# Two projections moved ahead of a layer boundary, and semaphores cleared inside the next layer, in a six-layer transformer kernel

## The chip, the cores and the metric

The kernel runs on the 8 cores of one Trainium2 chip, the same program on each with another share of the tokens. The metric is the device time of the slowest core in microseconds (us); the median of three runs is shown. Five engines of a core take part: TensorE (PE; its weight loads are PEld), VectorE (DVE), ScalarE (ACT), GpSimd (POOL) and SyncE (SP), which issues most DMAs. A "q" behind an engine's name stands for its sequencer: waits, drains, branches.

## The reference

Six layers stand one behind another, each adding to the tokens x (2 sequences of 1024 tokens, 256 features): a mixture of experts, softmax attention, the mixture again, a feed-forward layer with ternary weights, squared attention, the ternary layer again.

```python
x = x + 0.5 * _L0_ffn_ref(_layernorm(x, axis=-1), ...)
x = x + _L0_attn_ref(_layernorm(x, axis=-1), ...)
x = x + 0.5 * _L0_ffn_ref(_layernorm(x, axis=-1), ...)
x = x + 0.5 * _L1_ffn_ref(_layernorm(x, axis=-1), ...)
x = x + _L1_attn_ref(_layernorm(x, axis=-1), ...)
x = x + 0.5 * _L1_ffn_ref(_layernorm(x, axis=-1), ...)
```

In the squared attention, q and k are projections of the normalized x; each head of 16 features is normalized once more (mean and variance over the 16), and the squared scores take the place of the softmax:

```python
q = _feature_map(q, gamma, beta)      # layer norm of q * gamma + beta, over 16 features
k = _feature_map(k, gamma, beta)
attn = jnp.einsum('bqhd,bkhd->bhqk', q, k) ** 2
```

## The kernel before

Each core holds all 1024 tokens of its sequence in on-chip memory (`X`), in two halves of `CH` = 512 tokens (`NCH` = 2); 256 of them are its own, and the last two layers finish for those alone. The engines' programs are written out by hand, one function per engine inside an `nc.Block()`. A block ends with a meeting of all five engines: each drains and tells GpSimd, GpSimd releases all. In the page its instructions carry the line of the block (L589 for the experts, L872 for the ternary layer, L1751 for the attention's output, L1899 and L2015 for the two blocks of `feature_project`).

A layer runs inside `Core.layer()` (L101). When the layer's own blocks are through, `layer()` opens one more block in which SyncE clears the semaphores that the layer made (L111) and the other engines have nothing but the meeting at its end (L106). So between two layers there are two meetings, one behind the other; after the last layer too. There are six of these clearing blocks.

Inside a layer, work for the next layer is placed beside the steps of this one: `Beside` holds lists of (engine, step), and `beside.run("pe", s, pe)` issues what is placed at step s. In the first ternary layer (`ternary_ffn`, L872 on; 16 steps, `LAG` = 2) the first half of the squared layer's layer norm is placed so: TensorE turns the normalized tokens (`Norm.turn`, L452), ScalarE copies them to `x_turned`. TensorE's program there ends with the down projections of the last step (L917) and the column sums (`squares`, L906); then GpSimd takes a power (L956), VectorE adds the result to x (L990) and takes the token statistics of the second half (L159).

The squared layer begins with `feature_project` (L1899). TensorE's first block there: the projections of the first 512 tokens for the four groups of 128 features in the order m = 2, 3 (keys), 0, 1 (queries, for 256 tokens only), each into its own bank `PS[:, m, :]` (L1920); between the keys and the queries it turns the second half's normalized tokens (L452, in `norm.turn`), which VectorE makes in that block (`Norm.stats`, L415 to L423; GpSimd's power, L428; `Norm.normalize`, L438). Then the sums of squares of the four groups (L1929), the values (L1942) and the spreading of the reciprocal deviation (L1951). ScalarE takes each projection from its bank with the bias (L1966) and squared (L1967), and the square root (`deviation`, L1969); VectorE takes the reciprocal (L1993). The same then follows for the keys of the second half.

The weights `WT` of the projections are made during the second mixture layer (`FeatureWeights`), and `y_psum` tells ScalarE that a bank is filled.

## Time and profile before

| | us |
|---|---|
| median of 3 runs | 656.02 (655.05 to 656.48) |
| the profiled execution, its own time | 657.37 |
| its span, slowest core (6) | 654.5 |
| spans of all cores | 647.2 to 654.5 |
| TensorE busy | 538.2 (82%) |
| VectorE busy | 442.6 (68%) |
| ScalarE busy | 370.2 (57%) |
| GpSimd busy | 194.9 (30%) |

The profiled execution took 657.37 us for a span of 654.5, so 2.9 lie around the span; it is 1.35 above the median of the runs. Busy shares are means over six layers; the change touches the seams between the layers, so the views to read are those of a short stretch around a seam: the instructions of each engine in order of time, the sequencers' instructions of one line, and the granted clock of TensorE.
### The profile page before, as it was taken

How to read it: one execution, taken by the hardware profiler on the slowest of the kernel's cores; microseconds unless marked ns; L12 is line 12 of the kernel's file. 1: busy time of each engine (PE TensorE's matmuls, PEld its weight loads, DVE VectorE, ACT ScalarE, POOL GpSimd, SP SyncE). 2: the span in 40 equal slices, each digit the busy share in tenths (PEclk: the TensorE clock that was granted, in tenths of full speed). 3: DMA queues.
4: the chain of work that ended last, by engine and by line, in shares of the span. 5: the costliest groups of instructions: out<-in, count | busy, mean ns of one | idle time of the engine just before them, and what ended most of it. 6: DMA issues, size and time to landing. Idle time of an engine off the chain costs nothing. (4 is left out here: it accounts for less than half of the span.)

```text
span 654.5 us, 9520 instructions; the slowest of 8 cores (647.2 to 654.5 us)
## 1 busy us (share of the span) xinstructions
PE 538.2 (82%) x3310; PEld 248.3 (38%) x3310; DVE 442.6 (68%) x931; ACT 370.2 (57%) x567; POOL 194.9 (30%) x207
## 2 busy tenths in 40 slices
PE   0588879878989999999986669989689859799956
PEld 0334445532322222222232335556445435433435
DVE  3579997767769889989922357998865754362234
ACT  0656552336568888888877144544356525477624
POOL 1106774340014532132233001575035543000003
PEclk9699999789979999999999679999989989899979
DMA  8490000000000000000000000000000000000000
GB/s 233 130 271 2 1 1 2 0 25 11 9 2 10 1 1 1 2 1 1 2 1 0 1 1 2 1 2 1 1 1 0 1 3 0 0 17 1 2 1 17
DMA packets 8275, 12.36 MB, mean 19 GB/s; under 512 B 3700, under 2 KB 6324, under 8 KB 7972
## 3 DMA queue, kind: packets, MB, share of 16 engines
q1 hardware_dynamic: 7700, 11.24, 6.0%
q10 hardware_dynamic: 528, 0.52, 0.3%
q8 instruction: 26, 0.43, 0.3%
q14 instruction: 21, 0.17, 0.1%
HBM read 11.43 MB, written 0.26 MB: 18 GB/s over the span
## 5 line engine op out<-in xcount | busy, mean ns | idle before, releaser
L1499 ACT ACTIVATE pt<-banks 128x1024 f32<-128x1024 f32 x128 | 124.1, 1027 | 6.3 <-PE banks L1376 6.1
L1528 DVE TENSOR_REDUCE maxima<-banks 128x1 f32<-128x512 f32 x156 | 100.0, 682 | 11.4 <-PE banks L1363 11.1
L613 PE MATMUL banks<-x_high,w 128*128 128x512 f16 x208 | 80.8, 389 | 5.1 <-DVE moe_s L698 5.1
L613 PE MATMUL banks<-x_low,w 128*128 128x512 f16 x208 | 80.5, 387 | 0.0
L1389 PE MATMUL banks<-pt,v_aug 128*32 128x512 f32 x512 | 69.9, 618 | 9.8 <-POOL pt L1636 7.7
L1363 PE MATMUL banks<-k_stack,q_stack 48*128 48x512 f16 x206 | 65.9, 391 | 5.6 <-DVE o L1558 1.4
L635 PE MATMUL banks<-w,moe_h_halves 128*128 128x256 bf16 x416 | 56.5, 281 | 15.3 <-DVE moe_h_halves L703 12.7
L1376 PE MATMUL banks<-q_stack,k_stack 58*128 58x512 f16 x256 | 64.5, 389 | 0.7 <-ACT pt L1499 0.6
L680 ACT ACTIVATE moe_s<-banks 128x512 f32<-128x512 f32 x52 | 30.7, 595 | 45.8 <-PE banks L613 45.8
L1636 POOL TENSOR_TENSOR pt<-pt,mask_factor 128x512 f32<-128x512 f32 x32 | 40.5, 1266 | 47.9 <-ACT pt L1499 47.9
L635 PEld LDWEIGHTS banks<-w,moe_h_halves 128*128 128x128 f16 x416 | 40.1, 101 | 35.5 <-DVE moe_h_halves L703 21.2
L703 DVE TENSOR_TENSOR moe_h_halves<-moe_h,moe_h_halves 128x512 f16<-128x512 f32 x52 | 50.9, 978 | 1.4 <-ACT moe_h_halves L669 0.8
L669 ACT ACTIVATE moe_h_halves<-moe_h 128x512 f16<-128x512 f32 x52 | 32.6, 627 | 31.5 <-DVE moe_h L711 28.7
L698 DVE SCALAR_TENSOR_TENSOR moe_s<-banks,moe_scale,moe_s 128x512 f32<-128x512 f32 x52 | 38.5, 744 | 11.9 <-PE banks L613 7.8
L1458 ACT ACTIVATE positive_difference<-banks 128x512 f32<-128x512 f32 x50 | 29.1, 596 | 30.0 <-PE banks L1363 29.9
L1363 PEld LDWEIGHTS banks<-k_stack,q_stack 48*128 48x128 f16 x206 | 16.9, 94 | 66.6 <-DVE maxima L1525 23.1
L896 PE MATMUL banks<-x_high,wq_ternary 128*128 128x512 f16 (+1 forms) x96 | 34.7, 370 | 6.5 <-PEq L106 5.2
L1525 DVE CUSTOM_DVE_ANT_0 positive_difference<-banks,positive_difference 128x512 f32<-128x512 f32 x50 | 33.7, 684 | 9.2 <-PE banks L1363 8.5
L711 DVE TENSOR_TENSOR moe_h<-banks,moe_s 128x512 f32<-128x512 f32 x52 | 35.5, 682 | 3.0 <-PE banks L623 2.6
L2163 ACT ACTIVATE pt<-banks 128x512 f32<-128x512 f32 x48 | 28.3, 598 | 12.0 <-PE banks L2122 11.0
L896 PE MATMUL banks<-x_low,wq_ternary 128*128 128x512 f16 (+1 forms) x96 | 34.6, 369 | 0.0
L1619 POOL TENSOR_SCALAR max_scaled<-row_maxima 128x8 f32<-128x8 f32 x16 | 3.7, 234 | 97.9 <-DVE row_maxima L1536 97.5
(324 smaller groups left out, 962.2 us busy)
## 6 DMA issues: line engine op xcount, KB each, us to landing
w<-in_w SPq DMA_DIRECT2D x3, 832.0 KB, 9.5
w_gate_up<-in_w_gate_up SPq DMA_DIRECT2D x1, 2048.0 KB, 11.2
q_stack<-max_rows SPq DMA_DIRECT2D x128, 0.5 KB
w_proj<-in_w_proj SPq DMA_DIRECT2D x1, 1024.0 KB, 14.6
x<-in_x SPq DMA_DIRECT2D x1, 512.0 KB, 8.0
x<-in_x ACTq DMA_DIRECT2D x1, 512.0 KB, 8.5
wqk<-in_wqk SPq DMA_DIRECT2D x1, 512.0 KB, 11.4
copies<-in_copies SPq DMA_DIRECT2D x1, 512.0 KB, 6.6
```

The lines of the kernel that those rows point to most:

```text
L613: mm = pe.matmul(PS[:, bank, :], w[:, d, cols], src[:, d, n * CH:(n + 1) * CH], start=(d == 0 and q == 0), stop=(d == 1 and q == 1))
L635: mm = pe.matmul(Y[:, j, :], HP[:, b, part, j * P:(j + 1) * P], W["w2"][:, c, :], start=(c == 0 and part == 0 and j % 2 == 0), stop=(c == ...
L698: dve.scalar_tensor_tensor(out=S[:, b, :], in0=PS[:, 2 + s % 2, :], scalar=hs.scale[:, c:c + 1], in1=S[:, b, :], op0=ALU.mult, op1=ALU.mul ...
L703: dve.tensor_tensor(HP[:, s % 2, 1, :], H[:, s % 2, :], HP[:, s % 2, 0, :], ALU.subtract).then_inc(halves_ready, 1)
L711: dve.tensor_tensor(H[:, s % 2, :], PS[:, 4, :], S[:, s % RING, :], ALU.mult).then_inc(h_ready, 1)
L896: mm = pe.matmul(PS[:, bank, 0:CH], GU[:, d, cols_at(off + c * P, P)], src[:, d, n * CH:(n + 1) * CH], start=(d == 0 and q == 0), stop=(d ...
L1363: pe.matmul(take("max", a), QS[rows, p, j * P:(j + 1) * P], keys, start=True, stop=True).then_inc(a_ready, 1)
L1376: pe.matmul(PS[:, g, :], KS[rows, unit, st * P:(st + 1) * P], QS[rows, p, :], start=True, stop=True).then_inc(score_ready, 1)
L1389: mm = pe.matmul(PO[32 * g:32 * g + 32, :], VA[:, ev % NKV, st, :], PT[:, r % 2, g, :], start=(st == 0), stop=True, skip_group_check=True)
L1499: act.activation(PT[:, r % 2, heads, :], PS[:, heads, :], ACT.Exp).then_inc(exp_done, 1)
L1528: dve.tensor_reduce(M[:, p, cols_at(TPC * e + j, 1), half], PS[:, RING["max", a][0], :], X_AX, ALU.max).then_inc(max_done, 1)
L1636: pool.tensor_tensor(probs, probs, factor[:, :].unsqueeze(1).broadcast_to([P, GRP, P]), ALU.mult).then_inc(masked, 1)
```

## The change

Three things are changed.

1. `layer()` opens no clearing block any more. It keeps the layer's semaphores reserved while the next layer is built, and SyncE clears them in a block of the next layer (`clear_retired`), ahead of its own work there: before the loads of the experts' block, before the loads of `softmax_attention`, in a SyncE program of its own in the first ternary layer and in `feature_project`, and before the stores of the last layer. The last layer's semaphores are not cleared.
2. The semaphore `y_psum` is made by `FeatureWeights`, with a method `project` that holds the matmuls of L1920.
3. The first ternary layer's TensorE program gets one more call, `beside.run("pe", STEPS + LAG, pe)`, behind its last step. Placed there: the wait for the first half of `x_turned`, and the projections m = 2 and m = 3 of the first 512 tokens. In `feature_project` these two are left out.

```diff
@@ -84,7 +84,8 @@
     def __init__(self, nc):
         self.nc = nc
         self.stack = ExitStack()
-        self.used = []
+        self.used, self.retired = [], []
+        self.held, self.semaphores = ExitStack(), ExitStack()
         self.n = 0
 
     def sb(self, ctx, name, shape, dt):
@@ -93,7 +94,7 @@
 
     def sem(self, name):
         self.n += 1
-        handle = self.stack.enter_context(self.nc.semaphore(f"{name}_{self.n}"))
+        handle = self.semaphores.enter_context(self.nc.semaphore(f"{name}_{self.n}"))
         self.used.append(handle)
         return handle
 
@@ -101,16 +102,20 @@
     def layer(self):
 
         outer, self.stack, self.used = self.stack, ExitStack(), []
+        semaphores, self.semaphores = self.semaphores, ExitStack()
         with self.stack:
             yield
-            with self.nc.Block() as block:
-
-                @block.sync
-                def _(sp):
-                    for numbers in runs(handle.num for handle in self.used):
-                        sp.sem_clear(numbers)
-
-        self.stack = outer
+        assert not self.retired
+        self.held.close()
+        self.held, self.retired, self.used = self.semaphores, self.used, []
+        self.stack, self.semaphores = outer, semaphores
+
+    def clear_retired(self, sp):
+
+
+        for numbers in runs(handle.num for handle in self.retired):
+            sp.sem_clear(numbers)
+        self.retired = []
 
 
 def load_start(k, dram, X, C, L, W, raws):
@@ -590,6 +595,7 @@
 
             @block.sync
             def _(sp):
+                k.clear_retired(sp)
                 for dst, src, loaded in loads:
                     sp.dma_start(dst, src).then_inc(loaded, 16)
 
@@ -871,9 +877,15 @@
 
         with nc.Block() as block:
 
+            if out is None:
+                @block.sync
+                def _(sp):
+                    k.clear_retired(sp)
+
             if out is not None:
                 @block.sync
                 def _(sp):
+                    k.clear_retired(sp)
                     xv = out.rearrange("(i p) d -> p i d", p=P)
                     for n in range(NCH):
                         tiles = slice(n * TPC, (n + 1) * TPC)
@@ -927,6 +939,7 @@
                         if (s - LAG) % FC == FC - 1:
                             squares((s - LAG) // FC)
                     beside.run("pe", s, pe)
+                beside.run("pe", STEPS + LAG, pe)
 
             @block.scalar
             def _(act):
@@ -1655,6 +1668,7 @@
 
             @block.sync
             def _(sp):
+                k.clear_retired(sp)
                 sp.dma_start(bo[:, :], dram["bo"]).then_inc(bias_loaded, 16)
                 sp.dma_start(out.Wo[:, :, :], dram["wo"]).then_inc(out.loaded, 16)
                 stacks_done(sp, KEYS_STACKED - 1)
@@ -1818,6 +1832,12 @@
         self.centred = k.sem("centred")
         self.folded = k.sem("folded")
         self.copied = k.sem("fold_copied")
+        self.y_psum = k.sem("y_psum")
+
+    def project(self, pe, XT, m, tokens, bank):
+        for d in range(KD):
+            mm = pe.matmul(bank, self.WT[:, d, m, :], XT[:, d, tokens], start=(d == 0), stop=(d == 1))
+        mm.then_inc(self.y_psum, 1)
 
     def centre(self, dve):
         dve.wait_ge(self.k.late_loaded, 16 * self.k.n_late)
@@ -1874,7 +1894,7 @@
     with ExitStack() as ctx:
         Wv, GS, SP, epsq, CP, seen = (L[name] for name in (
             "wv1", "group_sum", "group_spread", "eps", "copies", "seen"))
-        WT, BT = weights.WT, weights.BT
+        BT = weights.BT
         q_zeroed = k.sem("q_zeroed")
         ones_set = k.sem("v_ones_set")
         YF = k.sb(ctx, "y", [P, 4, CH], F32)
@@ -1882,7 +1902,7 @@
         HL = k.sb(ctx, "y_parts", [P, NCH, 4, 2, CH], F16)
         SD = k.sb(ctx, "deviation", [GR, 2, CH], F32)
         RS = spare[0:GR, 0:2 * CH].rearrange("p (a n) -> p a n", a=2)
-        y_psum = k.sem("y_psum")
+        y_psum = weights.y_psum
         y_ready = k.sem("y_ready")
         sq_ready = k.sem("sq_ready")
         var_psum = k.sem("var_psum")
@@ -1898,6 +1918,10 @@
         norm.banks = (PS[:, 5, :], PS[:, 6, :])
         with nc.Block() as block:
 
+            @block.sync
+            def _(sp):
+                k.clear_retired(sp)
+
             @block.gpsimd
             def _(pool):
                 norm.rstd(pool, NCH - 1)
@@ -1916,10 +1940,8 @@
                         if n:
                             pe.wait_ge(sq_ready, place[n - 1, m] + 1)
                         w = width(m)
-                        for d in range(KD):
-                            mm = pe.matmul(PS[:, m, 0:w], WT[:, d, m, :], XT[:, d, n * CH:n * CH + w],
-                                           start=(d == 0), stop=(d == 1))
-                        mm.then_inc(y_psum, 1)
+                        if n or m in blocks[2:]:
+                            weights.project(pe, XT, m, cols_at(n * CH, w), PS[:, m, 0:w])
 
                     if n:
                         pe.wait_ge(sd_ready, n)
@@ -2335,6 +2357,9 @@
         beside = Beside()
         for_ffn.place(beside, 1, 0)
         for_squared.place(beside, 0, FC + 1)
+        beside.add("pe", NCH * FC + 2, lambda pe: for_squared.wait(pe, 0))
+        for m in (2, 3):
+            beside.add("pe", NCH * FC + 2, lambda pe, m=m: feature_weights.project(pe, XT, m, slice(0, CH), PS[:, m, :]))
         with k.layer():
             ternary_ffn(k, X, PS, XH, XL, WQ, C, fs, for_ffn, for_squared.stat_done, beside, None, NCH, CH)
         with k.layer():
```

On TensorE, around the end of the first ternary layer's program and the start of `feature_project`, there stood before (wqk_t are the projections' weights, ff_ss the sums that end the ternary layer; a branch row is the way into or out of a block):

```order
L452 MATMUL banks<-identf,ln_squared_xn 128x128 x4
L917 MATMUL banks<-wq_ternary,ff_h_halves 128x256 x16
L906 MATMUL banks<-ones,ff_ss 128x1 x4
L872 UNCONDITIONAL_BRANCH
L1909 UNCONDITIONAL_BRANCH
L1920 MATMUL banks<-x_turned,wqk_t 128x512 x4
L452 MATMUL banks<-identf,ln_squared_xn 128x128 x8
L1920 MATMUL banks<-x_turned,wqk_t 128x256 x4
```

and now, on the same engine in the same place:

```order
L457 MATMUL banks<-identf,ln_squared_xn 128x128 x4
L929 MATMUL banks<-wq_ternary,ff_h_halves 128x256 x16
L918 MATMUL banks<-ones,ff_ss 128x1 x4
L1839 MATMUL banks<-x_turned,wqk_t 128x512 x4
L878 UNCONDITIONAL_BRANCH
L1933 UNCONDITIONAL_BRANCH
L457 MATMUL banks<-identf,ln_squared_xn 128x128 x8
L1839 MATMUL banks<-x_turned,wqk_t 128x256 x4
```

The four calls with 512 columns now stand ahead of the meeting; the squared layer's block starts with the eight transposes.

On SyncE, from the end of the first mixture layer (its block ends with the first row) to the loads of the softmax layer, there stood before (ISA is a clear of a range of semaphores):

```order
L589 UNCONDITIONAL_BRANCH
L108 UNCONDITIONAL_BRANCH
L111 ISA
L106 UNCONDITIONAL_BRANCH
L1656 UNCONDITIONAL_BRANCH
L1658 DMA bo<-in_bo 128x256
L1659 DMA wo<-in_wo 128x512
```

and now:

```order
L594 UNCONDITIONAL_BRANCH
L1669 UNCONDITIONAL_BRANCH
L117 ISA
L1672 DMA bo<-in_bo 128x256
L1673 DMA wo<-in_wo 128x512
```

The clear has moved behind the branch into the softmax layer's block, ahead of its loads; the block of L106 is gone.

## Rows read from the trace of the kernel before

**Rows 1.** Spans and mean granted clock of two cores; core 6 is the slowest.

```profile
core 0: 650.4 us, clock 0.954
core 6: 654.5 us, clock 0.939
```

**Rows 2.** Lines L106, L111, core 6: count, ns min/median/max, first and last start.

```profile
L106 POOLq EVENT_SEMAPHORE  x12: 17/17/17, 137.7 to 654.4; - x12
...
L111 SPq EVENT_SEMAPHORE_RANGE_CLEAR  x8: 38/65/101, 137.6 to 654.2; - x8
```

**Rows 3.** TensorE's release at three seams: layer's last block, then clearing block.

```profile
L1751 PEldq EVENT_SEMAPHORE  x1: 51/51/51, 379.8 to 379.8; - x1
...
L106 PEldq EVENT_SEMAPHORE  x1: 51/51/51, 380.5 to 380.5; - x1
...
L872 PEldq EVENT_SEMAPHORE  x1: 51/51/51, 534.0 to 534.0; - x1
...
L106 PEldq EVENT_SEMAPHORE  x1: 51/51/51, 534.4 to 534.4; - x1
...
L872 PEldq EVENT_SEMAPHORE  x1: 51/51/51, 654.1 to 654.1; - x1
...
L106 PEldq EVENT_SEMAPHORE  x1: 51/51/51, 654.5 to 654.5; - x1
```

**Rows 4.** Time line, TensorE, core 6: start, us, what, [idle before <-releaser].

```profile
528.32 1.02 PE L906 MATMUL banks<-ones,ff_ss 128*128 128x1 f32 x8
534.54 6.73 PE L1920 MATMUL banks<-x_turned,wqk_t 128*128 128x512 f32 x8 [5.20 <-PEq L106]
541.11 1.04 PE L452 MATMUL banks<-identf,ln_squared_xn 128*128 128x128 f32 x8
541.98 1.89 PE L1920 MATMUL banks<-x_turned,wqk_t 128*128 128x256 f32 x8
543.80 2.77 PE L1929 MATMUL banks<-y_sq,group_sum 128*32 128x512 f32 x8
```

**Rows 5.** Time line, VectorE, core 6.

```profile
532.37 1.40 DVE L159 BATCH_NORM_STATS2 token_stats<-x 128x6 f32<-128x256 f32 x4
534.54 0.17 DVE L415 TENSOR_TENSOR ln_squared_w<-token_stats 128x4 f32<-128x4 f32 x1 [0.77 <-PEq L106]
...
536.52 1.38 DVE L438 TENSOR_SCALAR ln_squared_xn<-x,ln_squared_w,ln_squared_w 128x256 f32<-128x256 f32 x4 [1.12 <-POOL ln_squared_w L428]
547.32 3.34 DVE L1993 RECIPROCAL w<-deviation 32x512 f32<-32x512 f32 x1 [9.42 <-ACT deviation L1969]
```

**Rows 6.** Time line, ScalarE, core 6.

```profile
538.33 0.69 ACT L1966 ACTIVATE y<-banks,beta_t 128x512 f32<-128x512 f32 x1 [11.54 <-PE banks L1920]
...
545.03 1.28 ACT L1969 ACT_TABLE_LOAD   x1
546.61 0.68 ACT L1969 ACTIVATE deviation<-banks,eps 32x512 f32<-32x512 f32 x1 [0.30 <-PE banks L1929]
```

**Rows 7.** Stretches, core 6: stretch, us, PE PEld DVE ACT POOL busy, PEclk, DMA.

```profile
530.50:533.90 3.40, 0.00 (x0) 0.00 (x0) 3.06 (x8) 0.00 (x0) 0.14 (x1) 1.00 0.00 0
533.90:537.30 3.40, 2.76 (x4) 1.24 (x5) 1.57 (x10) 0.00 (x0) 1.01 (x1) 0.50 0.01 2
537.30:540.70 3.40, 3.40 (x6) 1.33 (x5) 0.60 (x2) 1.27 (x2) 2.74 (x1) 0.50 0.02 5
540.70:544.10 3.40, 3.40 (x19) 2.46 (x18) 0.00 (x0) 2.79 (x6) 3.40 (x3) 1.00 0.00 0
...
475.80:479.30 3.50, 3.28 (x8) 1.16 (x9) 0.00 (x0) 0.60 (x1) 0.00 (x0) 0.51 0.00 0
```

**Rows 8.** Time line, TensorE: last layer's start, core 0; first ternary layer's, core 6.

```profile
631.50 0.37 PE L896 MATMUL banks<-x_high,wq_ternary 128*128 128x256 f16 x1 [1.68 <-PEq L106]
...
634.38 0.27 PE L896 MATMUL banks<-x_high,wq_ternary 128*128 128x256 f16 x1
...
476.02 0.59 PE L896 MATMUL banks<-x_high,wq_ternary 128*128 128x512 f16 x1 [3.57 <-PEq L106]
```

## The prediction

> **What bounds the kernel now.** I read the spans of the cores first [rows 1]: core 6 sets the span at 654.5 us, core 0 ends 4.1 us earlier at a higher mean clock (0.954 against 0.939). So a core's time hangs on how long TensorE runs at its lower level, 1.2 GHz, and every term below has to be read against the granted clock. Then I read the sequencers' rows of the clearing block [rows 2]: GpSimd's x12 are two for each meeting, so there are six such blocks, from 137.7 to 654.4 us, and eight clears of 38 to 101 ns. Third, TensorE's release at a seam, once by the layer's own block and once by the clearing block [rows 3]; the difference of the two starts is what the clearing block adds. Last, the time lines of the three engines from 528 to 548 us [rows 4 to 6] and the clock there [rows 7].
>
> What they show at the seam between the ternary and the squared layer: TensorE ends its sums at 528.32 + 1.02 = 529.34 and is idle for 5.20 us, until the clearing block lets it go [rows 4]. VectorE is the one everybody waits for: its token statistics end at 532.37 + 1.40 = 533.77, the meeting follows, and its next row starts at 534.54 [rows 5]. TensorE then runs the two projections of the keys in 6.57 us (534.54 to 541.11), at the lower level [rows 4, 7]; the normalized tokens that it turns next were ready at 536.52 + 1.38 = 537.90 [rows 5]. Thus from 537.9 to 541.1 the transposes wait for the projections, not for VectorE. Behind them come transposes, projections of the queries and sums of squares, 541.11 to 546.57, and the deviation at 546.61 waits for these [rows 4, 6]; the reciprocal follows at 547.32 [rows 5].
>
> **The clearing blocks.** Each removed block gives its engines back what lies between the two releases: 380.5 - 379.8 = 0.7, 534.4 - 534.0 = 0.4, 654.5 - 654.1 = 0.4 us [rows 3]. The seams at 137, 475 and 634 us I take at 0.4, 0.4 and 0.3 as estimates, since they hold the same instructions as the three shown. The clears themselves move: one or two of at most 0.10 us each [rows 2], on SyncE. In the softmax layer they stand ahead of two loads that nothing needs before the layer's end; in the ternary, mixture and squared layers SyncE has nothing else to do; in the last layer it waits for VectorE's additions anyway. If that cover were gone, it would cost 0.1 to 0.2 us a layer. Nobody waits for a clear except through the meeting at the block's end, tens of microseconds later. Cost zero. Against the 0.7: part of it may be a late instruction of GpSimd that then shows in the next block, so its bound from below is 0.3.
>
> The three first blocks give 0.4 + 0.7 + 0.4 = 1.5 us of earlier start for the ternary layer. That start, 476.02, lies in a low stretch (clock 0.51 from 475.8 to 479.3) [rows 7, 8]. Where a start is moved forward inside a low stretch whose end stays put, the extra time does half the work. So 1.5 is worth between 0.75 and 1.5; I take **1.1**. The fourth block, **0.4**, moves VectorE's chain 1:1.
>
> **The two projections.** Moved are eight of the rows of L1920 with their weight loads; no DMA, no copy, no wait on another engine except for the first half of the turned tokens, which TensorE's own last steps of the ternary layer lie behind. Each row takes 0.82 us at the lower level (6.57 / 8) and half at full level, so 3.3 us. They start at 529.34, behind matmuls at full level (the clock is still 1.00 from 530.5 to 533.9 with TensorE idle, [rows 7]), and end near 532.6, ahead of VectorE's 533.77. The meeting doesn't wait for them: cost zero, cover 1.1 us. If they ran at the lower level they would end at 535.9 and hold the meeting by 2.1 us. ScalarE's first pair (538.33 before, [rows 6]) can start with the block and is off the path.
>
> What is late next: TensorE waits for the normalized tokens, 537.90 less 0.4 = 537.5. From there it has 546.57 - 541.11 = 5.46 us of work at full level (those rows ran at 1.00, [rows 7], or nearly). But it has been idle from 532.6 to 537.5, 4.9 us, where it was idle 5.20 us before and came back at the lower level. So it will again be at 1.2 GHz. How long? After 534.54 full level came back at 540.7, 6.2 us later; after 476.02 it came at 479.3, 3.3 us later; after 631.50 on core 0 a row still takes 0.37 us and at 634.38 it takes 0.27, 2.9 us later [rows 7, 8]. With a low stretch of S us the end lies at 537.5 + S/2 + 5.46: for S = 3.3, 544.6, which is 2.0 ahead of 546.57, of which 0.4 are the meeting: the projections are worth 1.6. For S = 6.2, 546.1, and they are worth 0.1. In other words, before the change the projections did the slow part under the cover of VectorE's chain, now the transposes and queries do it in the open. Bounds from outside: no low stretch, 543.0 and 3.2 us; low throughout, 548.4 and 2.3 us lost. I take **1.0**, nearer the short stretch: two of the three restarts shown are short, but the long one is this very place.
>
> The Trainium skill, TensorE: Matmul & The Clock Gate, Part 4 (PE-mode transpose), says that the full clock does not engage for transposes, as they don't count as TensorE's activity in the same way. The new block starts with eight transposes where the old one started with plain matmuls; by that rule the stretch would be the long one and the 1.0 would be 0.1. No row here separates transposes after an idle time from the idle time itself.
>
> **The sum.** Ahead at the fifth seam: 1.1 + 0.4 + 1.0 + 0.3 = 2.8 us. The last layer also starts in a low stretch (core 0: 631.50 to 634.3, [rows 8]), so again this is worth between 1.4 and 2.8; I take 2.1. The sixth block, 0.4, lies behind everything and counts in full. **2.5 us** in all: 657.4 - 2.5 = 654.9 for an execution like the profiled one, which was 1.35 above the median; against the median, 656.0 - 2.5 = **653.5**. With all terms low (0.75 + 0.4 + 0.1 + 0.3 = 1.55, halved 0.8, + 0.4) it is 1.2, 654.8; with all high (1.5 + 0.4 + 1.6 + 0.3 + 0.4) 4.2, 651.8.
>
> **The rivals.**
> - *The long low stretch.* The squared layer's restart stays at 1.2 GHz for some 6 us, so the projections buy 0.1. Then 1.1 + 0.4 + 0.1 + 0.3 = 1.9, three quarters of it 1.4, + 0.4 = 1.8: **654.2**. For it: the same place had 6.2 us before [rows 7]. Against: the two other restarts had full level back within 3.3 us [rows 7, 8]. Chance 0.23. The skill's rule above would make it the case.
> - *The blocks' time is not given back.* The release after the layer's own block is followed by fetching the next block's instructions; the clearing block may have hidden it, and only the last one (0.4) and the projections (1.0, three quarters of it) count: 1.2, **654.8**. Against: VectorE's first row starts 0.1 us behind the release of 534.4 [rows 3, 5], so nothing is being fetched then, though it may have been during the clearing block. Chance 0.12.
> - *Luck with the clock.* A start that moves 1 to 3 us can drop a whole low stretch in the squared or last layer. A stretch of 3.4 us costs 1.7: 2.5 + 1.7 = 4.2, **651.8**. For it: cores 0 and 6 differ by 4.1 us [rows 1] with the same program. Chance 0.12.
> - *Slower: the cold start.* Without the projections as warm-up, the first half of the squared layer runs low throughout. The point from which it decides: 537.5 + S/2 + 5.46 passes the old 546.57 at S = 7.2 us, 1.0 more than the longest seen. If S covers all of it, the end is 548.4, 1.8 later; and the second half, which runs the same kinds of rows, is taken to catch one more stretch like that of 475.8 to 479.3, at half of 3.4, 1.7. That is 3.5; less 1.1, 0.3 and 0.4 from the other seams, 1.7 slower: **657.7**. For it: the clock was low for 6.2 us already. Against: in both short restarts steady matmuls brought it back within 3.3 us. Chance 0.05.
>
> **How the numbers follow.** The forecast itself has chance 0.48. About 0.2% (1.3 us) is what a measurement of this kernel can tell from no change, so faster means below 654.7 and slower above 657.3. The forecast's own range, 651.8 to 654.8, is nearly all faster (0.46); of the long stretch 0.16 is, of the second rival 0.03, of the third all 0.12: faster 0.77, slower 0.05, the same the remaining 0.18. The range of 8 in 10 reaches from 651.2, a little under the third rival, to 655.4, which takes in the first two with half a microsecond for the spread of runs (655.05 to 656.48 before).
>
> **What would show it right or wrong.** No row with the line of a clearing block; one release per seam, and VectorE idle for about 0.4 us at the seam instead of 0.77. Eight rows of the projections directly behind the sums of L906's successor, 0.41 us each, ended before VectorE's statistics. TensorE idle for about 4.9 us, then eight transposes at the moment the normalized tokens are ready, at half clock; the deviation 0.5 to 2 us closer to the statistics' end than the 12.8 us from 533.77 to 546.61 of before. The forecast is wrong if the meeting comes later than the statistics, or if the deviation does not come closer at all; and if the distance shrinks but the span doesn't, the gain went into a low stretch behind it.

## The result

The changed kernel takes 654.19 us, the median of seven runs, where the kernel before takes 656.02. The ratio is 0.9971 (95% interval 0.9959 to 0.9984): 0.29% faster, 1.9 us. Forecast were 653.5 and a gain of 2.5. Some executions fall in a slower state, in which the cores of one die run at a lower clock (one of the change's seven took 667.07); the ratios go by the other executions alone, the medians by all.

The profiled execution of the change took 654.19 us; its slowest core is core 5.

First the span and the mean granted clock of that core:

```profile
core 5: 652.4 us, clock 0.941
```

The sequencers' rows of the change. The first three are TensorE's releases (count, ns, first and last start), the last is SyncE's clears:

```profile
L594 PEldq EVENT_SEMAPHORE  x1: 51/51/51, 475.7 to 475.7; - x1
L878 PEldq EVENT_SEMAPHORE  x1: 51/51/51, 533.9 to 533.9; - x1
L878 PEldq EVENT_SEMAPHORE  x1: 51/51/51, 652.3 to 652.3; - x1
...
L117 SPq EVENT_SEMAPHORE_RANGE_CLEAR  x6: 33/72/99, 137.0 to 633.3; - x6
```

One release stands at each seam where there were two [rows 3], and the clears, at most 99 ns each, have moved into the layers. Now the time line of TensorE on core 5 of the change, from the end of the ternary layer:

```profile
528.23 1.05 PE L918 MATMUL banks<-ones,ff_ss 128*128 128x1 f32 x8 [0.17 <-POOL ff_ss L980]
529.14 3.68 PE L1839 MATMUL banks<-x_turned,wqk_t 128*128 128x512 f32 x8
537.45 1.70 PE L457 MATMUL banks<-identf,ln_squared_xn 128*128 128x128 f32 x8 [4.63 <-DVE ln_squared_xn L443]
538.94 3.01 PE L1839 MATMUL banks<-x_turned,wqk_t 128*128 128x256 f32 x8
541.88 2.77 PE L1951 MATMUL banks<-y_sq,group_sum 128*32 128x512 f32 x8
...
552.70 6.45 PE L1839 MATMUL banks<-x_turned,wqk_t 128*128 128x512 f32 x8
```

VectorE and ScalarE there:

```profile
532.30 1.41 DVE L164 BATCH_NORM_STATS2 token_stats<-x 128x6 f32<-128x256 f32 x4
534.03 0.17 DVE L420 TENSOR_TENSOR ln_squared_w<-token_stats 128x4 f32<-128x4 f32 x1 [0.32 <-PEq L878]
...
544.69 0.68 ACT L1991 ACTIVATE deviation<-banks,eps 32x512 f32<-32x512 f32 x1 [0.56 <-PE banks L1951]
...
561.59 0.68 ACT L1991 ACTIVATE deviation<-banks,eps 32x512 f32<-32x512 f32 x1 [1.14 <-PE banks L1951]
```

And the stretches of that core (busy time of PE, PEld, DVE, ACT, POOL, then the granted clock):

```profile
537.80:541.20 3.40, 3.40 (x13) 2.95 (x12) 0.00 (x0) 1.50 (x3) 3.40 (x2) 0.50 0.03 5
541.20:544.60 3.40, 3.40 (x13) 1.14 (x11) 0.00 (x0) 2.65 (x5) 3.26 (x2) 1.00 0.00 0
551.40:554.80 3.40, 3.31 (x6) 1.57 (x6) 2.72 (x7) 1.46 (x3) 0.00 (x0) 0.51 0.00 0
554.80:558.30 3.50, 3.50 (x5) 1.44 (x5) 0.00 (x0) 1.27 (x2) 0.00 (x0) 0.51 0.00 0
558.30:561.70 3.40, 3.02 (x7) 0.51 (x7) 0.00 (x0) 1.38 (x3) 0.00 (x0) 1.00 0.00 0
```

What the reader is to see: the eight projections start behind the sums, end at 529.14 + 3.68 = 532.82 and lie under VectorE's statistics, which end at 533.71. VectorE's idle time at the seam is 0.32 us where it was 0.77 [rows 5]. TensorE is idle until the normalized tokens come (537.45) and restarts at 1.2 GHz: the eight transposes take 1.70 us, where they took 1.04 [rows 4]. The deviation starts 10.98 us behind the statistics' end; before it was 12.84 [rows 5, 6]. So far everything is as forecast. The rows below show the other half of the story. The keys' projections of the second half of the tokens, at 552.70, take 6.45 us, for TensorE is at 1.2 GHz from 551.4 to 558.3. Before, the same rows took 5.40, and only one stretch of 3.4 us was low; the kernel before, core 6, TensorE's row and three stretches:

```profile
554.10 5.40 PE L1920 MATMUL banks<-x_turned,wqk_t 128*128 128x512 f32 x8
```

```profile
550.90:554.30 3.40, 3.31 (x9) 1.26 (x9) 2.26 (x5) 1.26 (x2) 0.00 (x0) 1.00 0.00 0
554.30:557.80 3.50, 3.50 (x5) 1.44 (x5) 1.75 (x5) 0.93 (x3) 0.00 (x0) 0.51 0.00 0
557.80:561.20 3.40, 3.02 (x7) 0.66 (x6) 0.00 (x0) 2.44 (x4) 0.00 (x0) 1.00 0.00 0
```

One core could be chance, so each kernel's trace was cut at four events of every core, and the means over the eight cores stand below, in us. *Statistics*: from the start to the end of the last statistics row ahead of the squared layer. *First*: from there to the first `deviation`. *Second*: from the first `deviation` to the second. *Rest*: from there to the end. *Low*: TensorE's time at 1.2 GHz behind the statistics, idle or not. The experiments of the next section stand in the same table.

| kernel | statistics | first | second | rest | end | low |
|---|---|---|---|---|---|---|
| before | 532.4 | 12.74 | 15.33 | 90.6 | 651.0 | 23.5 |
| the change | 531.1 | 11.15 | 16.90 | 90.9 | 650.0 | 27.6 |
| e1 clears only | 530.8 | 11.32 | 16.86 | 90.8 | 649.8 | 26.8 |
| e2 projections only | 533.1 | 12.39 | 15.49 | 92.6 | 653.6 | 29.3 |
| e3 filler | 530.6 | 9.30 | 14.69 | 91.1 | 645.7 | 17.1 |
| e4 blocks doubled | 535.4 | 11.82 | 16.76 | 93.0 | 657.0 | 32.8 |
| e5 filler, unmoved | 530.9 | 9.33 | 14.48 | 91.3 | 645.9 | 17.4 |
| e6 reordered | 530.2 | 6.16 | 14.48 | 91.5 | 642.4 | 18.2 |
| e7 reordered, padded | 530.9 | 6.44 | 13.44 | 91.7 | 642.5 | 14.3 |
| e8 filler, padded | 529.2 | 9.89 | 13.44 | 91.7 | 644.1 | 13.9 |
| e9 more filler | 529.9 | 6.54 | 13.44 | 88.1 | 638.0 | 3.3 |
| e10 as e7, unmoved | 531.0 | 9.60 | 13.44 | 91.9 | 646.0 | 15.9 |

(The end is a mean over cores; the time of a run is that of the slowest core and 1.7 to 2.9 us around its span.) From the statistics to the end the change takes 118.9 us, and before it was 118.7. The first half gained 1.6 us, the second lost 1.6, and the low time rose from 23.5 to 27.6 us. What is left at the end of the trace on the mean of the cores, 1.0 us, was gained ahead of the statistics (1.3, of which the rest loses 0.3). On the slowest cores, 6 before and 5 now, it is otherwise: their statistics end at 533.77 and 533.71, and 1.8 of the 2.1 us between their spans lie in the rest, where core 6 of before was low for 18.2 us (12.7 on its other seven cores) and core 5 of the change for 15.6.

### The profile page after: what moved, and what is told of

Same layout as the page of the kernel before. It is cut to its first block and busy times, and to the rows that moved or that the text cites. A ratio compares the mean times of both kernels' runs of the same rounds, so it can differ in the third digit from the quotient of the medians.

```text
span 652.4 us, 9452 instructions; the slowest of 8 cores (647.6 to 652.4 us)
## 1 busy us (share of the span) xinstructions
PE 539.0 (83%) x3310; PEld 246.9 (38%) x3310; DVE 441.7 (68%) x931; ACT 370.7 (57%) x567; POOL 195.5 (30%) x207
## 5 line engine op out<-in xcount | busy, mean ns | idle before, releaser
L1541 DVE TENSOR_REDUCE maxima<-banks 128x1 f32<-128x512 f32 x156 | 100.1, 682 | 12.6 <-PE banks L1376 12.3
L1376 PEld LDWEIGHTS banks<-k_stack,q_stack 48*128 48x128 f16 x206 | 17.1, 94 | 68.9 <-DVE maxima L1541 25.4
```

The costliest lines, as they stand in the source:

```text
L1376: pe.matmul(take("max", a), QS[rows, p, j * P:(j + 1) * P], keys, start=True, stop=True).then_inc(a_ready, 1)
L1541: dve.tensor_reduce(M[:, p, cols_at(TPC * e + j, 1), half], PS[:, RING["max", a][0], :], X_AX, ALU.max).then_inc(max_done, 1)
```

## The experiments

All ran with the kernel before as their companion on the same chip. Each ratio is against it, with its 95% interval. The expectations call the theories by letters. A: the move's 1.6 us in the first half are real, and are lost again in the second. C: with TensorE kept busy the unmoved projections end when the normalized tokens are ready, so the move is worth nothing in this order of the program. D: the low stretch between the two deviations follows the matmuls whose operands fill only 32 rows. E: the move becomes worth something once nothing behind it waits for the normalized tokens. The rest is said in the expectations themselves.

**e1: the clears alone.** The change without its third part, the projections at their old place:

```diff
-                        if n or m in blocks[2:]:
-                            weights.project(pe, XT, m, cols_at(n * CH, w), PS[:, m, 0:w])
+                        weights.project(pe, XT, m, cols_at(n * CH, w), PS[:, m, 0:w])
...
-        beside.add("pe", NCH * FC + 2, lambda pe: for_squared.wait(pe, 0))
-        for m in (2, 3):
-            beside.add("pe", NCH * FC + 2, lambda pe, m=m: feature_weights.project(pe, XT, m, slice(0, CH), PS[:, m, :]))
```

> Clearing blocks removed as in the change, the projections left in the squared layer. Theory A (the trace of the change read seam by seam: the 1.6 us that the projections win in the squared layer's first half are lost again in its second half and behind it, so the six clearing blocks carry the whole gain): 1.5 to 2.3 us faster than before, the same as the change itself within 0.5; from the end of the token statistics to the first deviation 12.4 us, from there to the second 15.3 us, as before. Theory B (as predicted: the projections are worth 1.0 us at the end): 0.8 to 1.2 us faster than before.

Measured: 655.03 against 656.42 us, ratio 0.9978 (0.9966 to 0.9989). By the ratio that is 1.4 us, in neither theory's range (1.5 to 2.3, 0.8 to 1.2). In the table its first and second half are those of the change within 0.2 us, 11.32 and 16.86, and not the 12.4 and 15.3 of theory A. TensorE in e1, core 7:

```profile
535.01 5.51 PE L1839 MATMUL banks<-x_turned,wqk_t 128*128 128x512 f32 x8 [4.75 <-PEq L878]
540.36 1.04 PE L457 MATMUL banks<-identf,ln_squared_xn 128*128 128x128 f32 x8
...
553.87 6.33 PE L1839 MATMUL banks<-x_turned,wqk_t 128*128 128x512 f32 x8
```

The projections stand behind the meeting as before, but take 5.51 us in place of 6.73 [rows 4], since full level came back while they ran; and the second half has the same 6.33 as the change has 6.45. So "1.6 won, 1.6 lost" is not the signature of the move: removing the blocks does it alone, by putting the restart at another place against TensorE's low stretches. Theory A falls.

**e2: the projections alone.** The kernel before with parts 2 and 3 of the change, its clearing blocks kept:

```diff
+                beside.run("pe", STEPS + LAG, pe)
...
+        beside.add("pe", NCH * FC + 2, lambda pe: for_squared.wait(pe, 0))
+        for m in (2, 3):
+            beside.add("pe", NCH * FC + 2, lambda pe, m=m: feature_weights.project(pe, XT, m, slice(0, CH), PS[:, m, :]))
```

> The two projections moved as in the change, the six clearing blocks kept. Theory A: no change against before, within 0.5 us; the first deviation comes 11 to 11.5 us after the statistics instead of 12.8, but the second deviation 16.5 to 17 us after the first instead of 15.3, with TensorE at 1.2 GHz for 6.8 us in that stretch instead of 3.4. Theory B: 0.8 to 1.2 us faster than before, and the distance from the first to the second deviation stays 15.3.

Measured: 657.54 against 656.42 us, ratio 1.0015 (1.0003 to 1.0027), a little slower. TensorE in e2, core 0, and two stretches of it:

```profile
530.28 3.68 PE L1826 MATMUL banks<-x_turned,wqk_t 128*128 128x512 f32 x8
539.03 1.97 PE L452 MATMUL banks<-identf,ln_squared_xn 128*128 128x128 f32 x8 [5.07 <-DVE ln_squared_xn L438]
540.79 3.62 PE L1826 MATMUL banks<-x_turned,wqk_t 128*128 128x256 f32 x8
```

```profile
538.10:541.50 3.40, 2.47 (x10) 2.38 (x11) 0.87 (x3) 1.06 (x2) 2.47 (x1) 0.50 0.02 5
541.50:544.90 3.40, 3.40 (x8) 1.92 (x8) 0.00 (x0) 1.42 (x5) 3.40 (x3) 0.50 0.00 0
```

The projections are hidden here too (530.28 + 3.68 = 533.96), but TensorE then stays low from 538.1 to 544.9, 5.9 us of it behind the first transpose. That is the long low stretch of the first rival, and by the prediction's formula, with S = 5.9, the move is worth 0.3 us. The table says 12.39 against 12.74: seven cores have 12.6 and one, with a short stretch, 11.1 (and 16.6 in the second half, as theory A had it for all). So alone the move buys 0.2 us on seven cores of eight, and the rest of the kernel is 2.0 us longer; the low time behind the statistics grows by 5.8. Between e1 and the change it buys 11.32 - 11.15 = 0.17.

The spans of the executions that the ratios go by say the same. The mean over cores and executions is 651.8 us for the kernel before (19 executions beside e1 and e2), 649.6 for e1 (10), 649.6 for the change (6) and 652.8 for e2 (10). The kernel before had 651.1 to 651.8 on the three chips that it ran on, so the equality of e1 and the change holds to some 0.7 us; their ratios, 0.9978 and 0.9971, have overlapping intervals. That the move adds anything to the clearing blocks' gain isn't shown; alone it costs 1.0 us.

**e3: TensorE kept busy.** The change with 4 matmuls behind the moved projections and 15 ahead of the transposes. These fillers multiply what lies in memory, and nobody reads their results; all that is computed otherwise stays:

```diff
+def fill(pe, bank, XH, WQ, count):
+    for _ in range(count):
+        pe.matmul(bank, WQ[:, 0, 0:P], XH[:, 0, 0:CH], start=True, stop=True)
...
+                            fill(pe, PS[:, 0, :], XH, WQ, 15)
                             for d in range(KD):
...
+        beside.add("pe", NCH * FC + 2, lambda pe: fill(pe, PS[:, 0, :], XH, WQ, 4))
```

> The change with 4 filler matmuls of 512 columns behind the moved projections and 15 ahead of the transposes, whose results nobody reads, so that TensorE is idle for less than 1 us around the meeting. Theory A (the idle time of 4.6 us puts TensorE at 1.2 GHz for the transposes and what follows): full level through the first half, the first deviation 9.5 to 10 us after the statistics instead of 11.0 to 11.4. If the second half then still holds two low stretches the end is the same as the change within 0.7 us; if it holds one, 1.5 to 2.5 us faster than the change. Rival (TensorE's clock is not what the first half waits for): the deviation stays at 11 us after the statistics, and the end is the same.

Measured: 652.14 against 656.42 us, ratio 0.9929 (0.9914 to 0.9944). TensorE in e3, core 7:

```profile
534.12 1.03 PE L1881 MATMUL banks<-x_high,wq_ternary 128*128 128x512 f16 x4
535.49 3.40 PE L1881 MATMUL banks<-x_high,wq_ternary 128*128 128x512 f16 x15 [0.35 <-PEq L878]
538.92 1.09 PE L457 MATMUL banks<-identf,ln_squared_xn 128*128 128x128 f32 x8
```

The transposes run at full level (1.09 us) and the first half takes 9.30 us on every core: 1.85 less than in the change, which is the S/2 of the prediction's formula for S = 3.7. It is a little below the 9.5 to 10 expected, and by the ratios the gain over the change is 2.8 us, above the 1.5 to 2.5. The fillers don't hold the transposes up: VectorE's normalized tokens are ready at 537.48 + 1.39 = 538.87, when they end.

**e4: each clearing block twice.** The kernel before with a second block of the same kind:

```diff
+            with self.nc.Block() as block:
+
+                @block.sync
+                def _(sp):
+                    sp.sem_clear(runs([self.used[0].num])[0])
```

> The kernel before with a second clearing block behind each of the six (it clears one semaphore once more). If a block costs what lies between the two releases, 0.3 to 0.45 us each and all on the path: 1.9 to 2.6 us slower than before; with the starts inside low stretches counting half: 1.3 to 1.9 slower. Rival (a block hides behind the fetching of the next block's instructions, or most of its time is): under 0.6 us slower.

Measured: 660.80 against 656.42 us, ratio 1.0070 (1.0057 to 1.0083), 4.6 us more, far above both ranges expected (1.3 to 2.6) and the rival's 0.6. TensorE's three releases at the fourth seam, core 7:

```profile
L878 PEldq EVENT_SEMAPHORE  x1: 51/51/51, 536.8 to 536.8; - x1
...
L106 PEldq EVENT_SEMAPHORE  x1: 51/51/51, 537.1 to 537.1; - x1
...
L113 PEldq EVENT_SEMAPHORE  x1: 51/51/51, 537.4 to 537.4; - x1
```

From the second to the third release the added block takes 0.3 us here, and 0.32, 0.33, 0.55, 0.32, 0.32, 0.33 us at the six seams of core 0: 2.2 us. The other 2.4 of the 4.6 are no instruction of the blocks: the low time behind the statistics is 32.8 us against 23.5. That fits an added block costing its length and what the shifted restarts lose to the clock, but no run separates the two. By their length alone, blocks like these six would give 2.2 us when removed (in the kernel before the two releases lie 0.33 to 0.68 apart on core 6, 2.5 us in all); the change shows 1.9 in all.

**e5: e1 with filler, projections unmoved.** All 19 fillers of e3 stand at the end of the ternary layer's program, where the change has the projections:

```diff
+        beside.add("pe", NCH * FC + 2, lambda pe: fill(pe, PS[:, 0, :], XH, WQ, 19))
```

> Clearing blocks removed, projections left in the squared layer, and 19 filler matmuls in the place where the change put them. Theory C (what the move is worth hangs on the clock alone: at full level the two projections take 3.3 us and fit between the meeting and the normalized tokens, which come 3.4 us after it): the first deviation 9.3 us after the statistics, as in the run with the projections moved and fillers, and the end within 0.7 us of that run. Rival (the move frees 3 us on TensorE that the chain needs): the deviation 11 us or more after the statistics, 2 to 3 us slower than that run.

Measured: 650.39 against 655.17 us, ratio 0.9924 (0.9911 to 0.9937), the same as e3's. TensorE in e5, core 6:

```profile
528.54 4.26 PE L1881 MATMUL banks<-x_high,wq_ternary 128*128 128x512 f16 x19
533.43 3.67 PE L1839 MATMUL banks<-x_turned,wqk_t 128*128 128x512 f32 x8 [0.63 <-PEq L878]
536.94 1.04 PE L457 MATMUL banks<-identf,ln_squared_xn 128*128 128x128 f32 x8
```

At full level the unmoved projections take 3.5 us and end where the normalized tokens come; the first half is 9.33 against e3's 9.30. With the clock out of the way, the move buys nothing: the projections fill a gap in which TensorE had to wait anyway. Theory C stands. Between the deviations the cores are split: 15.33 us on five cores of e3 and four of e5, 13.63 on the others.

**e6: another order in `feature_project`.** The change, with the queries' projections and the keys' sums of squares ahead of the transposes, ScalarE's copies of the turned tokens behind the square root, and the wait for these copies only ahead of the second half of the values:

```diff
                     for m in blocks:
-                        if n == 0 and m == blocks[2]:
-                            for d in range(KD):
-                                norm.turn(pe, NCH - 1, d)
...
                     for m in blocks:
+                        if n == 0 and m == blocks[2]:
+                            for d in range(KD):
+                                norm.turn(pe, NCH - 1, d)
                         pe.wait_ge(sq_ready, place[n, m] + 1)
...
-                    if n == 0:
-                        norm.wait(pe, NCH - 1)
                     for i in range(2):
+                        if n == 0 and i == 1:
+                            norm.wait(pe, NCH - 1)
```

> The change, and besides: the projections of the queries and the sums of squares of the keys stand ahead of the transposes on TensorE, the copies of the transposed tokens behind the square root on ScalarE, and the wait for them only ahead of the second half of the values. Theory C (the chain to the deviation needs no token of the second half, it only stood behind them in the program; and TensorE has work while VectorE normalizes): the first deviation 5.5 to 6.5 us after the statistics instead of 11 to 11.4, no low stretch before it, and 3 to 6 us faster than the change at the end. Rival (something behind it bounds the first half, the values or the ones that GpSimd sets): the deviation comes early but the first spread still 15 us after the statistics, and the end is within 1 us of the change.

Measured: 649.08 against 655.17 us, ratio 0.9909 (0.9894 to 0.9924). The first half falls from 11.15 to 6.16 us on the mean of the cores.

**e7: e6 with the spreading over 128 rows.** The spreading of the reciprocal deviation multiplies 32 rows; here its weights and the reciprocal have 96 more rows of zeros, which GpSimd sets beside VectorE's normalization, so that the same sums are made over 128 rows:

```diff
-        RS = spare[0:GR, 0:2 * CH].rearrange("p (a n) -> p a n", a=2)
+        RS = spare[:, 0:2 * CH].rearrange("p (a n) -> p a n", a=2)
...
+                pool.memset(RS[:, :, :], 0.0).then_inc(padded, 1)
...
-    group_spread = np.zeros((4 * P // HD, 4, P), np.float32)
+    group_spread = np.zeros((P, 4, P), np.float32)
```

> As e6_reorder, and the spreading of the reciprocals (L1973 of the change) is a matmul over 128 rows, 96 of them zeros, instead of 32. The work and the moving columns are the same; GpSimd sets 1024 columns to zero beside other work. Theory D (TensorE falls to 1.2 GHz in the second half because the spreads over 32 rows ahead of it do not keep it up): no low stretch between the two deviations, the distance 13.6 us instead of 15.3 or 16.9, and 1 to 3 us faster than e6_reorder. Rival (the half microsecond of idle ahead of the spreads does it): the low stretches and the time are those of e6_reorder.

Measured: 646.86 against 655.17 us, ratio 0.9875 (0.9862 to 0.9888). Four stretches: first of e6, core 6, behind its spreading over 32 rows (542.9 to 546.4), then of e7, core 5, behind the one over 128 (544.1 to 547.6):

```profile
547.00:550.40 3.40, 3.40 (x5) 1.34 (x5) 1.23 (x4) 1.26 (x3) 0.00 (x0) 0.52 0.00 0
550.40:553.80 3.40, 3.02 (x7) 0.48 (x6) 0.00 (x0) 1.68 (x3) 0.00 (x0) 1.00 0.00 0
```

```profile
547.00:550.40 3.40, 3.40 (x9) 1.69 (x10) 2.45 (x6) 2.39 (x5) 0.00 (x0) 1.00 0.00 0
550.40:553.80 3.40, 3.02 (x8) 0.71 (x7) 0.00 (x0) 1.81 (x4) 0.00 (x0) 1.00 0.00 0
```

The stretch behind the spreading is at 1.2 GHz in e6 and at full level in e7. In e6 the cores are split, four with 13.63 us between the deviations and four with 15.33; in e7 all eight have 13.44. The idle time ahead of the spreading is 0.42 us on core 5 of both, so the rival falls. Over all kernels with fillers or the new order, a low stretch lies between the deviations on 13 of 24 cores without the padding (e3, e5, e6) and on none of 32 with it (e7 to e10). That holds for theory D in these kernels; the kernel before and the change weren't run with the padding. What it is worth at the end is less clear: the mean over cores and executions is 642.9 us for e6 and 642.8 for e7, and only the slowest core's, 647.3 against 645.1, shows the 2.2 us by which the ratios differ.

**e8: e3 with the same padding**, nothing else changed.

> As e3_filler, with the spreads padded to 128 rows. Theory D: the five cores of e3_filler that had a low stretch of 3.4 us between the deviations have none, and all show 13.6 us there: 0 to 1.5 us faster than e3_filler. Rival: 15.3 us on most cores as before.

Measured: 650.68 against 655.17 us, ratio 0.9923 (0.9909 to 0.9938), against e3's 0.9929. The deviations come to 13.44 us apart on all cores, which is 1.25 better than e3, but the first half grows by 0.6 (9.30 to 9.89) and the rest by 0.5. Both together are 1.1 of the 1.25. The 0.6 are the padding's own: VectorE's normalization takes 1.98 us beside GpSimd's zeros, where it took 1.39 in e3. Core 2 of e8:

```profile
532.98 0.95 POOL L1934 MEMSET w<- 128x1024 f32 x1
533.06 1.98 DVE L443 TENSOR_SCALAR ln_squared_xn<-x,ln_squared_w,ln_squared_w 128x256 f32<-128x256 f32 x4 [1.12 <-POOL ln_squared_w L433]
```

e7 and e10 have the same 1.97, e6 has 1.38; it is most likely also the 0.28 us that e7's first half lost against e6. No run sets the zeros at another place. Where the rest lost its 0.5 isn't settled by these runs.

**e9: e7 with fillers at three seams**: 14 at the end of the second mixture layer's TensorE program, 11 behind the last spreading, 15 ahead of the transposes and 6 behind them in the squared layer's output.

```diff
+            if warm:
+                fill(pe, PS[:, 7, :], *warm, 15)
             if norm is not None:
...
+            if warm:
+                fill(pe, PS[:, 7, :], *warm, 6)
...
+                fill(pe, PS[:, 0, :], XH, WQ, 11)
...
+            beside.add("pe", NCH * JC + LEAD + 1, lambda pe: fill(pe, PS[:, 0, :], XH, WQ, 14))
```

> As e7_reorder_pad, with fillers in three more places where TensorE waits between layers or blocks: 14 at the end of the second mixture layer, 11 at the end of the squared layer's first block, 15 and 6 around the transposes at the end of the squared attention. Theory C (each restart after an idle time of 2 us or more costs 1.5 to 3.4 us at 1.2 GHz, and fillers avoid it): no low stretch at the start of the ternary layer (1.7 us), one less in the squared layer's second block (up to 1 us, since ScalarE and VectorE are nearly as busy there), none at the start of the last layer (1.3 us): 2.5 to 4.5 us faster than e7_reorder_pad. Rival (these stretches lie beside work of the other engines): under 1 us faster, or slower where fillers stand in the way.

Measured: 641.66 against 655.64 us, ratio 0.9787 (0.9769 to 0.9806): the best version made, 2.1% faster than before. By the ratios that is 5.8 us better than e7, more than the 2.5 to 4.5 expected; the means of the traces' ends are 4.5 apart. The low time behind the statistics falls from 14.3 us (e7) to 3.3, and the rest from 91.7 to 88.1. The slowest core's span and clock, and TensorE's fillers between two blocks of the squared layer, core 0:

```profile
core 0: 641.1 us, clock 0.957
```

```profile
559.01 2.54 PE L1885 MATMUL banks<-x_high,wq_ternary 128*128 128x512 f16 x11
561.84 0.38 PE L2060 MATMUL banks<-y_parts,copies 128*128 128x256 f16 x2 [0.30 <-PEq L1929]
```

They end 0.3 us ahead of the next block's first matmul, where e7 has 2.43 us of idle time. They are a little too many: from the last spreading to that matmul it is 4.65 us on all cores, 4.42 in e7. What they give back is more, as the next 16 matmuls take 1.91 us where they took 3.55.

**e10: e7 with the projections unmoved**, and 19 fillers in their place, so that the clock is kept apart from the move:

```diff
-                        if n or m in blocks[2:]:
-                            weights.project(pe, XT, m, cols_at(n * CH, w), PS[:, m, 0:w])
+                        weights.project(pe, XT, m, cols_at(n * CH, w), PS[:, m, 0:w])
...
+        beside.add("pe", NCH * FC + 2, lambda pe: fill(pe, PS[:, 0, :], XH, WQ, 19))
```

> As e7_reorder_pad, with the two projections back behind the meeting and 19 fillers in their place, so that TensorE stays at full level. Theory E (what the move is worth depends on what stands behind it: in the changed kernel the wait for the normalized tokens, in the reordered one work that needs no such wait): the first deviation 9 to 9.6 us after the statistics instead of 6.4, 2 to 3.5 us slower than e7_reorder_pad at the end. Rival (the move is worth nothing here either, as with e5_filler_unmoved): the same within 0.7 us.

Measured: 650.65 against 655.64 us, ratio 0.9920 (0.9902 to 0.9937), where e7 has 0.9875: the move is worth 3.2 us in the first half (9.60 against 6.44) and 0.45% at the end, about 3 us. Neither kernel has any low time there. TensorE in e7, core 5:

```profile
529.00 3.68 PE L1839 MATMUL banks<-x_turned,wqk_t 128*128 128x512 f32 x8
...
533.88 1.97 PE L1839 MATMUL banks<-x_turned,wqk_t 128*128 128x256 f32 x8 [1.21 <-PEq L878]
535.78 1.90 PE L1953 MATMUL banks<-y_sq,group_sum 128*32 128x512 f32 x4
537.90 1.09 PE L457 MATMUL banks<-identf,ln_squared_xn 128*128 128x128 f32 x8 [0.21 <-DVE ln_squared_xn L443]
```

and in e10, core 6:

```profile
533.84 5.40 PE L1839 MATMUL banks<-x_turned,wqk_t 128*128 128x512 f32 x16 [0.63 <-PEq L878]
539.16 1.90 PE L1957 MATMUL banks<-y_sq,group_sum 128*32 128x512 f32 x4
541.00 1.09 PE L457 MATMUL banks<-identf,ln_squared_xn 128*128 128x128 f32 x8
```

In e7 the work that needs no normalized tokens now fills the gap before them, and the eight moved rows are really gone from the path; in e10 they stand in it, and everything behind is 3.1 us later. Theory E stands.

## Why the prediction was right, and where it was not

- **Time and sign.** 654.19 us lies in the range and in the case "faster"; the gain was 1.9 us for a forecast of 2.5, whose sum holds a term that was not there (three quarters of 1.0 us) and misses two of 1.6 us that cancel. That it came so near is in part luck: in e4, with the blocks doubled, 2.4 us came on top of the blocks' own 2.2, with 9.3 us more of low time behind the statistics.
- **The clearing blocks ahead of the statistics, forecast 1.1 by then.** The statistics end 1.3 us earlier on the mean of the cores. The direct length of such a block is 0.32 to 0.55 us (e4), against 0.4 and 0.7 taken from [rows 3]. Right in size in this pair of traces, but one pair is weak evidence. Of the kernels with the same program up to there, the two with the blocks (before, e2) end the statistics at 532.4 and 533.1, and the eight without them (all but e9, which has an earlier filler) at 529.2 to 531.1, 530.6 on the mean. By these it is 2.2 us, so the term may have been too small.
- **The fourth block, forecast 0.4, one to one.** VectorE's idle time fell from 0.77 to 0.32 us, 0.45. The rival "not given back" is out.
- **The clears at no cost.** At most 99 ns each on SyncE, and e1, which has them, is 0.22% faster. Right.
- **The projections hidden.** 3.68 us, ended 0.9 us ahead of the statistics; forecast 3.3 and 1.1. Right.
- **The projections worth 1.0: this step failed.** The formula, 537.5 + S/2 + 5.46, held: with the transposes at 537.45 and full level back at 541.2, S is 3.75 and the formula gives 544.8; the deviation came at 544.69. On the eight cores S is 3.0 to 4.4, and the first half 10.75 to 11.44 us. What was wrong is the other end of the difference. The prediction set the changed seam against a fixed 546.57 of before, with 6.2 us of low level under the projections. But that low stretch moves as well when the blocks go: in e1 the unmoved projections take 5.51 us in place of 6.73. Against the right companion the move is worth 0.17 us (the change against e1), and alone it is worth 0.2 on most cores (e2, where the long stretch of the first rival did come, S = 5.9) and the kernel is 0.15% slower at the end. Behind the clock lies a plainer reason: at full level the projections need 3.5 us and the normalized tokens come 3.5 us behind the meeting, so the move frees a gap that was there to be filled (e5 equals e3).
- **No term for the second half: a step left out.** The prediction carried the gain of the squared layer's seam to the last layer's start and charged a quarter of it there. The traces have the charge elsewhere and in full: 1.6 us between the two deviations, where 6.8 us are low instead of 3.4. It was named only as part of the slower rival, "the second half is taken to catch one more stretch", at 1.7 us. That part came; the rest of that rival, the cold first half, did not, since S was 3.7 and not over 7.2. The prediction's own last sign had it: the distance from the statistics shrank, and the gain went into a low stretch behind it.
- **The rule on transposes.** The Trainium skill, TensorE: Matmul & The Clock Gate, Part 4 (PE-mode transpose), says that the full clock does not engage for transposes; that was read as speaking for the long stretch. In the change full level came back 3.7 us behind the first transpose on core 5, in e2 after 5.9, and before, behind plain matmuls, after 6.2 [rows 7]: restarts led by transposes and by plain matmuls show both lengths. In e3 and e7 the transposes ran at full level, 1.09 us. The trace doesn't bear the rule out as a price here; no run has transposes alone behind an idle time.
- **What stays open.** Why the two halves exchange just 1.6 us, that is, which restart gets the short stretch, was seen in five kernels (the two halves add up to 27.9 to 28.6 us in before, the change, e1, e2 and e4) and not forced by an edit. That the 1.0 us between the two traces' means is less than the runs' 1.9 needs no cause: from one execution of the kernel before to the next on one chip, the mean over the cores scatters by 0.5 to 0.6 us (one standard deviation), and the traced one has 651.0 where the 38 others on record have 651.1 to 651.8, by chip.

## What to carry to other kernels

When work is moved off a path, ask first what the engine would have done in that time: a move into a gap pays only when the work behind it no longer waits for the same thing, as in e7 against e10. Where TensorE restarts at 1.2 GHz after each seam, compare a change with a version that has the same shift of the restart, never with the kernel before alone, and count a gain only at the next seams. If TensorE's low time is a few per cent of the span, filling its idle time before each restart is worth more than shortening the seam (by the ratios 2.8 us for e3 against the change and 5.8 for e9 against e7, where the seams' shortening gave 1.9).

## What the runs showed of the hardware

- An empty block between layers, its meeting included, costs 0.32 to 0.55 us directly (e4, core 0), but doubling all six of them cost 4.6 us where the sum of the direct costs is 2.2.
- The spreading over 32 rows, in an otherwise busy stretch, was followed by a fall to 1.2 GHz on four of eight cores in e6 (0.52 from 547.0 to 550.4 on core 6); the same matmuls over 128 rows were followed by none between the deviations, on any core of e7 to e10, and took 3.46 us in place of 3.45.
- Fillers of 512 columns in float16 kept the clock at full level over a meeting: 19 of them took 4.26 us in e5, and the next matmul, 0.63 us later, ran at full level.
- GpSimd setting 128x1024 float32 numbers to zero (0.95 us) beside VectorE's normalization (four rows of 128x256 float32) came with 1.97 us for these rows in e7, e8 and e10, where they took 1.38 or 1.39 in e3, e5 and e6 without it.
